# Attention over a graph of 2708 nodes: TensorE's loop over query tiles written out, the other engines' loops kept

## The edit

The tensor engine's `all_steps` writes out all T tiles and the last turn, with constants in place of the pass register; the loop of the other four engines stays as it was. The order of the work on each engine is the same.

```diff
@@ -526,6 +526,10 @@
                     else:
                         step(m, u, h, lambda _back: True)
 
+            if eng.engine == mybir.EngineType.PE:
+                for t in range(T + 1):
+                    tile(t // 2, t % 2)
+                return
             for t in range(3):
                 tile(t // 2, t % 2)
             pairs(eng, 3, T - 1, tile)
```

## The program it belongs to

```python
keys    = jnp.einsum('nj,hjk->hnk', node_matrix, Wks)
queries = jnp.einsum('nj,hjk->hnk', node_matrix, Wqs)
values  = jnp.einsum('nj,hjk->hnk', node_matrix, Wvs)
atts = jnp.einsum('hqk,hmk->hqm', queries, keys) / key_dim ** 0.5
atts = atts - 1e+16 * (1.0 - adj)[None, :, :]
atts = jax.nn.softmax(atts, axis=-1)
return jnp.einsum('hqm,hmk,hko->qo', atts, values, Wo)
...
x = _layernorm(x + _L0_gnn_ref(...), axis=-1)
x = _layernorm(x + _L1_gnn_ref(...), axis=-1)   # relu(adj @ x @ W.T + b)
x = _layernorm(x + _L2_gnn_ref(...), axis=-1)   # softmax(h h.T) times a node softmax
x = _layernorm(x + _L3_gnn_ref(...), axis=-1)   # normalized adjacency
```

## The kernel as it stood

| | us |
|---|---|
| time, median of 3 runs (2665.36 to 2668.89) | 2666.68 |
| span of the profiled execution | 2664.4 |
| TensorE busy (94%) | 2511.2 |
| VectorE busy (58%) | 1549.8 |
| ScalarE busy (51%) | 1364.3 |
| GpSimd busy (43%) | 1134.1 |
| score products (L667), busy | 478.2 |
| idle of TensorE just before them | 48.8 |
| of it put down to issue | 34.7 |

### Profiler output for the unedited kernel

The page is one execution under the profiler, slowest core; times in us unless marked ns, Lnnn a source line. Parts: engine busy times, 40 slices in busy tenths (PEclk is TensorE's granted clock), DMA queues, the critical chain, the costliest instruction groups (busy, mean ns, idle before and its releaser), DMA issues. The chain is left out here.

```text
span 2664.4 us, 67769 instructions
## 1 busy us (share of the span) xinstructions
PE 2511.2 (94%) x25068; PEld 1583.2 (59%) x25068; DVE 1549.8 (58%) x3014; ACT 1364.3 (51%) x2024; POOL 1134.1 (43%) x967
## 2 busy tenths in 40 slices
PE   7997999999999999999969998999999999979998
PEld 6885776767777777777734443774444444434443
DVE  3346887878878788778832222554545556633222
ACT  3336887877878778778823221323424334423221
POOL 0006887878778778778800222001111111110222
PEclk9998999999999999999989999999999999989999
DMA  3117999999999899999843564314556668543554
GB/s 131 63 56 154 188 179 162 189 168 172 174 167 176 161 177 177 162 172 186 150 125 101 203 207 147 107 36 129 153 164 164 178 178 219 145 136 100 203 201 142
DMA packets 777899, 412.88 MB, mean 155 GB/s; under 512 B 690656, under 2 KB 711904, under 8 KB 769248
## 3 DMA queue, kind: packets, MB, share of 16 engines
q1 hardware_dynamic: 777696, 409.82, 66.4%
HBM read 201.15 MB, written 38.44 MB: 90 GB/s over the span
## 5 line engine op out<-in xcount | busy, mean ns | idle before, releaser
L803 DVE CUSTOM_DVE_ANT_0 att_scores<-att_slots,att_adj 128x1024 f32<-128x1024 f32 x528 | 576.1, 1091 | 75.4 <-PE att_slots L667 33.7
L622 POOL TENSOR_TENSOR att_part_low<-att_scores,att_part_high 128x1024 f16<-128x1024 f32 x352 | 575.4, 1651 | 73.0 <-ACT att_part_high L787 61.7
L748 ACT ACTIVATE att_scores<-att_scores,att_nmax 128x1024 f32<-128x1024 f32 x528 | 551.9, 1046 | 23.5 <-DVE att_lifted L814 19.5
L667 PE MATMUL att_slots<-l_kk,att_q 128*128 128x512 f16 x2112 | 478.2, 363 | 48.8 <-issue 34.7
L1337 PE MATMUL a_ps<-l_y,a_adj 128*128 128x512 f16 (+1 forms) x1936 | 429.9, 381 | 9.0 <-DVE a_adj L1351 4.7
L757 ACT ACTIVATE att_near_high<-att_ps_t 128x512 f16<-128x512 f32 x528 | 258.5, 524 | 223.8 <-PE att_ps_t L678 220.4
L822 DVE TENSOR_TENSOR att_near_low<-att_ps_t,att_near_high 128x512 f16<-128x512 f32 x528 | 316.4, 599 | 66.1 <-ACT att_near_high L757 65.6
L1337 PEld LDWEIGHTS a_ps<-l_y,a_adj 128*128 128x128 f16 (+1 forms) x1936 | 182.6, 98 | 256.3 <-issue 40.2
L667 PEld LDWEIGHTS att_slots<-l_kk,att_q 128*128 128x128 f16 x2112 | 199.0, 100 | 213.2 <-issue 54.1
L1082 PE MATMUL edge_ps_o<-l_sup,edge_pt_high 128*128 128x512 f16 x968 | 288.1, 379 | 0.0
L1321 ACT ACTIVATE a_adj<-l_adj 128x2816 f16<-128x2816 f32 x44 | 112.0, 2550 | 298.4 <-DMA l_adj<-in_adj_cols 278.4
(11 more groups left out here) (149 smaller groups left out, 3865.0 us busy)
## 6 DMA issues: line engine op xcount, KB each, us to landing
l_adj<-in_adj_cols SPq DMA_DIRECT2D x44, 1408.0 KB, 6.2
l_adj_tiles<-in_adj SPq DMA_DIRECT2D x22, 1354.0 KB, 6.0
att_adj<-in_adj SPq DMA_DIRECT2D x66, 384.0 KB, 4.3
p_x_in<-x SPq DMA_DIRECT2D x66, 256.0 KB, 2.6
att_q<-q_rows SPq DMA_DIRECT2D x44, 256.0 KB, 3.8
a_xres<-x SPq DMA_DIRECT2D x44, 256.0 KB, 2.8
scores_rows<-edge_raw SPq DMA_DIRECT2D x8, 842.0 KB, 3.5
p_x_in<-in_x SPq DMA_DIRECT2D x22, 256.0 KB, 2.7
```

The lines of the kernel that those rows point to most:

```text
L622: nc.gpsimd.tensor_tensor(out=part[1][:, v, lo:lo + width], in0=sc[:, v, lo:lo + width], in1=part[0][:, v, lo:lo + width], op=ALU.subtract ...
L667: mm = nc.tensor.matmul(slots[:, slot, z:z + w], q[:, u, h % 2, a, h // 2, :], kk[:, h, lo + z:lo + z + w], start=a == 0, stop=a == 1)
L748: nc.scalar.activation(sc[:, v, lo:lo + width], sc[:, v, lo:lo + width], ACT.Exp, bias=nmax[:, v:v + 1], scale=-1.0).then_inc(exp_done, 1)
L803: nc.vector.tensor_tensor_reduce(out=sc[:, v, lo:lo + width], in0=slots[:, (NC * h + c) % 2, 0:width], in1=adj[:, u, lo:lo + width], scale ...
```

## Forecast, written ahead of the run

The prediction took TensorE to set the pace in attention: 2666.7 us, less 55 for its eight jumps back, plus 2 for the other engines' jumps, gives 2614 us, 8 times in 10 between 2605 and 2632.

## On the chip

New time over old: 0.9815, so faster.

The kernel now takes 2616.99 us, the median of four runs (2614.65 to 2618.33), beside 2667.78 us before (2665.36 to 2668.95). The ratio is 0.9815 with a 95% interval of 0.9801 to 0.9829, so 50.8 us are gone. The forecast was 2614 us, between 2605 and 2632. The profiled execution of the changed kernel was the slowest of its four: 2618.33 us, with a span of 2616.5.

The account below looks back on a forecast made before the run.

Parts of the forecast that it names:

- The jump back of TensorE: Attention loop, end of each pass: removing TensorE's jump saves 6.8 us at each of eight jumps, 55 us in all.
- two parts: At TensorE's jump in attention: 3.83 us standing for issue, then a clock of 0.79 over the 24 us around it.
- No pause from the longer program: Written-out attention tiles on TensorE: no pause expected from fetching a longer program, as in the first three tiles.
- The rival in which TensorE would pause for its program at the full transfer queues: Attention's 19 formerly looped tiles: 38 fetch pauses cost 203 us net, for 2870 us; slower by over 0.2% given 0.03.
- The jumps of the other engines: Attention pass ends: jumps hidden under TensorE's may return; VectorE's put at 0 to 2 us a pass, likeliest 0.3.

## Afterwards

### Why the prediction was right

**The jump back of TensorE is the main cause.** The forecast took it for 6.8 us a pass and eight jumps, 55 us. Measured in the loop it was 54.8 us: eight passes took 825.9 us before and 771.1 after. With the jumps taken two times instead of eight, the kernel took 2629.98 us, 13.0 more than with none (2616.99); with a loop of a single pass, where no jump is taken, it took 2616.52. So the cost goes with the jumps taken. Computed waits have no part in it that shows: with two jumps TensorE still had 270 of the 288 fused register instructions that it had in attention before, and the loop took 13.1 us more than written out, for two jumps. The single pass says nothing of the waits, as its program had constants in their place. The jump costs what it does because the code at its target is fetched again: with TensorE's body cut to one tile, so that it jumped 17 times, the kernel took 2627.53 us, only 10.5 more than with no jump, and the instruction queue moved 0.07 MB in 800 us instead of 1.75.

**What a jump costs was read rightly as two parts.** One is the standstill: "issue" before the score products was 34.7 us in 16 stops, two at each jump, 4.3 us a jump. The other is the clock. Over the eight passes TensorE's busy time fell from 791.24 to 768.89 us for the same instructions, 22.4 us or 2.8 a jump, and its idle time from 34.7 to 2.2 us, 32.4 in all. Together they are the 54.8. The granted clock was 1.00 while TensorE was busy without a break, and 0.79 over the 24 us with the first jump, which lies between full speed (2.4 GHz) and the lower level (1.2 GHz). In the old loop with the jump announced to TensorE's sequencer at the head of each pass, 2641.68 us, the two stops were 0.33 and 2.13 us, the clock stayed at 1.00, and only the stops were lost, 2.5 us a pass.

**No pause from the longer program.** The forecast expected none from fetching the longer program, as the first three tiles were written out already and free of such stops. The trace after has no issue before TensorE's multiplications between 230 and 1230 us. The old loop was no saving in fetches either: between 370 and 1170 us the instruction queue moved 1.75 MB before and 1.56 MB after, because a body of two tiles is too long to be held and was fetched anew in each pass. The rival in which TensorE would pause for its program at the full transfer queues, for 2870 us, didn't come about.

**The jumps of the other engines.** The forecast put 0.3 us a pass, 2 us in all, on VectorE's own jump, which stood hidden behind TensorE's. This was a mis-sized term: VectorE stands 0.20 us for it at the first jump in the trace after and not at all at the others, TensorE loses nothing, and a pass takes 96.4 us, exactly two clean tiles. The other engines' bodies are short. When TensorE's body was cut to one tile, the kernel lost 0.6 us a jump instead of 6.85, and 0.48 us of waiting stood already before the loop's first tile, where no jump had been taken. TensorE never waited for issue, and all engines together took 4 instruction packets in 800 us instead of 95, their own loops included.

**What was left out of the sum.** 54.8 us went from the loop and 50.8 us from the measured time. The forecast took the rest of the kernel for unchanged. By stretch of the profiled executions, in us, with the single pass as a second execution of what is the same program for TensorE:

| | before | written out | single pass |
|---|---|---|---|
| start to the mark of the loop's first pass | 401.8 | 402.8 | 403.4 |
| eight passes | 825.9 | 771.1 | 771.6 |
| mark of the last pass to attention's last store | 125.9 | 125.1 | 127.4 |
| from there to the end | 1310.8 | 1317.5 | 1312.5 |

In the written-out kernel's profiled execution the loss stands in the last row, mainly in the next projection, where a tile of x arrived 1.99 us late and the clock dipped to 0.72. Its 1317.5 us are that execution's own: the four other kernels of this study took 1312.1 to 1312.8. The single pass lost 1.6, 1.5 and 1.7 us in three different stretches. So no one place holds the missing 4 us. They are of the size by which executions of one kernel differ here (2665.36 to 2668.95 before, 2614.65 to 2618.33 after), but all five kernels with another loop on TensorE took 1.3 us or more longer than the kernel before from the last store on, and whether the change has a part in that stays open. The forecast came out 3 us low: it added 2 us for the other engines' jumps, which cost nothing, and had nothing for these 4 us, nor for the 1.1 us by which the kernel before measured higher with its fourth run.

**Which body is held.** A body of about 94 KB was run again without a fetch, one of about 188 KB was not, and the jump of the longer one cost 3.83 us of standstill at the first pass's end. The limit lies somewhere between the two. The Trainium skill, page "Runtime: NRT & Kernel Launch", section "Instruction fetch mechanics", says that TensorE's instruction memory takes 2048 instructions, is filled in blocks of 16 KiB, and that "a taken branch whose target isn't in the current 2-page window forces a DMA fetch of the target page before execution can continue". The traces agree on the stall (those 3.83 us) and on the size of a block (1.56 MB in 95 packets). They are also in line with the capacity: a body of 1440 load and multiply records was held, one of 2880 was not. They don't agree with a window of two blocks: 94 KB, nearly six blocks, were run again with 4 packets fetched in 800 us, and there the measurement decides.

### What to carry to other kernels

Where TensorE sets the pace, compare the period of a loop's pass with the time of its undisturbed parts. What is missing at the pass's end, as "issue" and as a lower clock behind it, is the price of the jump, and here it could be read before anything was built: 55 us, where the loop gave 54.8 and the whole kernel 50.8. Nearly all of it falls due only when the body is longer than what the engine holds: cut the body below that (94 KB was held here, 188 KB wasn't; it gave 39 of the 51 us, the rest going to the waits and register work of that form), or write the loop out where it is long anyway, since its code is then fetched in every pass in any case. Only the engine with the long body needs it; the others' short loops can stay as they are.

### What was not expected of the hardware

Announcing a jump ahead moved part of the stop rather than removing it: 3.83 us became 0.33, the second stop grew from 0.79 to 2.13, and the end of the loop, where the jump wasn't taken, got a stop of 2.3 us of its own. The clock stayed at 1.00 around the pair of stops of 0.33 and 2.13 us, dipped to 0.86 behind the one of 2.3 us, and was 0.79 around the one of 3.83 us, so that the longer stop cost more than its length.
